# Thirteen of 32 residual additions moved from GpSimd instructions to accumulating DMAs

### What does this kernel compute?

```python
def _L0_conv_ref(x, w1, gamma1, beta1, mean1, var1, w2, gamma2, beta2, mean2, var2):
    out = _conv(bsign(_pad(x)), bsign(w1))
    out = jax.nn.relu(_bn(out, gamma1, beta1, mean1, var1))
    out = _conv(bsign(_pad(out)), bsign(w2))
    out = _bn(out, gamma2, beta2, mean2, var2) + x
    return jax.nn.relu(out)

x = x + _L0_conv_ref(_gn(x), ...)
```

### Which lines change?

For odd images below 27 (1, 3, ..., 25) GpSimd issues one DMA that adds `u` to `xs` in SBUF, in place of four additions. The DMA counts up a semaphore of its own for each slot of `u`, and the store and the residual wait for that one. The DMA is issued when image `i`'s relu is done, in the place of the first two additions.

```diff
+        x_added = [sem(f"x_added{j}") for j in range(BATCH)]
...
+        def by_dma(i):
+
+            return i % 2 == 1 and i < B - TAIL
+
         def added(i):
 
-            return sum(ADDS // HALVES if n >= B - TAIL else ADDS for n in range(i + 1))
+            return sum(0 if by_dma(n) else ADDS // HALVES if n >= B - TAIL else ADDS for n in range(i + 1))
+
+        def wait_added(eng, i):
+
+            if by_dma(i):
+                eng.wait_ge(x_added[i % BATCH], 16 * (i // BATCH + 1))
+            else:
+                eng.wait_ge(out_ready, added(i))
...
             for i in range(B - TAIL):
-                sp.wait_ge(out_ready, added(i))
+                wait_added(sp, i)
                 sp.dma_start(out_dram[i], xs[:, i, :]).then_inc(stored, 16)
...
-                    dve.wait_ge(out_ready, added(i - BATCH))
+                    wait_added(dve, i - BATCH)
...
+                if by_dma(i):
+                    if h0 == 0:
+                        pool.wait_ge(v_ready, i + 1)
+                        pool.dma_start(image(i), u[:, i % BATCH, :], accum_op=ALU.add).then_inc(x_added[i % BATCH], 16)
+                    return
                 if h0 == 0:
                     pool.wait_ge(v_ready, i + 1)
```

### Where does the old version spend its time?

The page is one execution under the profiler, slowest core; times in us unless marked ns, Lnnn a source line. Parts: engine busy times, 40 slices in busy tenths (PEclk is TensorE's granted clock), DMA queues, the critical chain, the costliest instruction groups (busy, mean ns, idle before and its releaser), DMA issues.

```text
span 166.6 us, 2366 instructions
## 1 busy us (share of the span) xinstructions
PE 142.1 (85%) x625; PEld 59.6 (36%) x625; DVE 149.5 (90%) x288; ACT 134.4 (81%) x150; POOL 136.3 (82%) x232
## 2 busy tenths in 40 slices
PE   7566999789999979997999889997999979999500
PEld 2223444243344424442444334442444334444100
DVE  2499999999999999999999999999996999886891
ACT  3247757899979997999889997999799996979640
POOL 1754524953999999999999999999999999999990
PEclk9999999999999999999999999999999999999955
DMA  5999999999997151133233333115123333324388
GB/s 145 323 419 407 393 410 393 377 394 390 333 394 317 76 213 60 75 126 132 120 126 130 126 126 126 72 76 229 47 88 128 126 126 126 130 86 166 150 303 303
DMA packets 10524, 34.49 MB, mean 207 GB/s; under 512 B 1296, under 2 KB 1296, under 8 KB 10512
## 3 DMA queue, kind: packets, MB, share of 16 engines
q1 hardware_dynamic: 10368, 34.35, 53.0%
q10 hardware_dynamic: 144, 0.00, 0.0%
HBM read 17.57 MB, written 16.78 MB: 206 GB/s over the span
## 4 chain that ended last, share of the span: by engine, by line
POOL 50%; DVE 23%; issue 8%; PE 5%; ACT 5%; DMA 4%; DVEq 1%; SPq 1%; POOLq 0%; ACTq 0%
POOL xs L631 39%; DVE bn L331 8%; DVE u L402 4%; DVE diffs L376 4%; DMA xs<-x 4%; POOL rstd L604 3%; PE acc L682 2%; ACT u L301 2%; PE acc L721 2%; POOL gtmp L596 2%; ACT planes L274 1%; ACT planes L259 1%; POOL gtmp L598 1%; PE acc L703 1%; DVE xs L425 1%
## 5 line engine op out<-in xcount | busy, mean ns | idle before, releaser
L631 POOL TENSOR_TENSOR xs<-xs,u 128x256 f32<-128x256 f32 x116 | 99.4, 888 | 2.1 <-ACT u L301 0.7
L721 PE MATMUL acc<-diffs,w_sign 128*128 128x512 bf16 x324 | 80.0, 383 | 3.5 <-DVE diffs L376 2.4
L376 DVE TENSOR_TENSOR diffs<-planes 128x1088 bf16<-128x1088 bf16 x54 | 45.0, 852 | 5.4 <-ACT planes L274 5.4
L703 PE MATMUL acc<-planes,w_sum 128*128 128x512 bf16 x162 | 44.5, 383 | 4.9 <-DVE u L402 4.9
L721 PEld LDWEIGHTS acc<-diffs,w_sign 128*128 128x128 bf16 x324 | 30.8, 97 | 45.6 <-DVE diffs L376 6.4
L331 DVE BATCH_NORM_STATS2 bn<-xs 128x6 f32<-128x512 f32 x64 | 42.7, 678 | 3.6 <-DMA xs<-x 3.6
L402 DVE SCALAR_TENSOR_TENSOR u<-acc,y_scale,xs 128x512 f32<-128x512 f32 x62 | 42.5, 727 | 0.9 <-POOL xs L631 0.7
L301 ACT ACTIVATE u<-u,z_bias,rstd 128x1024 f32<-128x1024 f32 x31 | 38.4, 1239 | 1.6 <-DVE u L402 1.6
L259 ACT ACTIVATE planes<-xs,neg_mean 128x1024 bf16<-128x1024 f32 x32 | 36.8, 1150 | 3.2 <-POOL neg_mean L562 2.4
L274 ACT ACTIVATE planes<-acc,th_bias 128x1024 bf16<-128x1024 f32 x32 | 35.6, 1112 | 4.3 <-PE acc L721 2.1
L287 ACT COPY acc<-acc 128x512 f32<-128x512 f32 x50 | 29.3, 585 | 10.8 <-PE acc L703 10.8
(11 more groups left out here) (59 smaller groups left out, 47.8 us busy)
## 6 DMA issues: line engine op xcount, KB each, us to landing
xs<-x SPq DMA_DIRECT2D x31, 512.0 KB, 5.7
out<-xs SPq DMA_DIRECT2D x27, 512.0 KB, 2.6
out<-xs SPq DMA_DIRECT2D x10, 256.0 KB, 2.3
w_raw<-w SPq DMA_DIRECT2D x2, 384.0 KB, 6.9
xs<-x SPq DMA_DIRECT2D x2, 256.0 KB, 3.1
prm_sb<-prm ACTq DMA_DIRECT2D x1, 4.0 KB, 3.1
```

The source lines that it names most:

```text
L376: nc.vector.tensor_tensor(diffs[l][:, q].rearrange("p e r c -> p e (r c)"), even, odd, ALU.subtract).then_inc(diffs_ready[l], 1)
L631: nc.gpsimd.tensor_tensor(xi, xi, u[:, i % BATCH, half(h, ADDS)], ALU.add).then_inc(out_ready, 1)
L703: ins = nc.tensor.matmul(sums[:, 0, :], w_sum[:, l, k, :], planes[l][:, i % SLOTS[l], EROWS:EROWS + HR, k:k + W], start=(k == 0), stop=(k ...
L721: ins = nc.tensor.matmul(sums[:, e, :], w_sign[:, l, e * KW + k, :], diffs[l][:, q, e, :, k:k + W], start=False, stop=(k == KW - 1), skip_ ...
```

### How long did it take before?

| | before |
|---|---|
| time of the profiled execution | 168.48 us |
| its span | 166.6 us |
| PE busy | 142.1 us (85%) |
| DVE busy | 149.5 us (90%) |
| ACT busy | 134.4 us (81%) |
| POOL busy | 136.3 us (82%) |
| chain that ended last | POOL 50%, DVE 23%, issue 8%, PE 5%, ACT 5%, DMA 4% |
| in the chain, `xs` L631 on POOL | 39% |
| 16 DMA engines, share of the span | 53.0% (hardware queue q1) |

### What did the forecast say?

From 45 to 150 us no engine was idle for long, and VectorE lost about 13 us to GpSimd's additions. 168.0 - 3.0 (loop) - 0.5 (GpSimd's backlog at the end) = 164.5 us, range 161.5 to 168.6.

### What happened to the run time?

The kernel now needs 4.5% less time.

The kernel takes 160.47 us (median of 4 runs, 159.88 to 161.19) against 168.10 us before (167.89 to 168.37): ratio 0.9547, 95% interval 0.9501 to 0.9592. That is 7.6 us faster; 164.5 us was predicted, with 161.5 to 168.6 as the range.

The account below looks back on a forecast made before the run.

Parts of the forecast that it names:

- VectorE gets back four tenths of 13 us, 5 us: From 45 to 150 us, VectorE waits about 13 us for a resource GpSimd's additions hold; 5 us should come back.
- The loop shortens by 3 us of the 5: In the loop, TensorE and ScalarE, 91 to 96 per cent busy, and semaphore coupling let 3 us of VectorE's 5 count.
- GpSimd's backlog at the end adds about 0.5 us: At the kernel's end, GpSimd's additions stand in the chain just before the final residuals; a further gain of about 0.5 us.
- An issue costs GpSimd one to three microseconds: On GpSimd, 13 DMA issues cost 13 to 39 us in all, in exchange for 38 us of additions.
- The transfers are not waited for: DMA engines are busy 0.30 and 0.26; first reader some 20 us later, so no waits, except perhaps during the loads.
- The way to the other side: On GpSimd, differences delay descriptor writing; at 5 us an issue, 27 us more work, some 2 at the end: 170 us; slower 0.20.

### Why was the prediction wrong?

**The main cause.** Before the change GpSimd's line of work was full: it was busy for 28.48 of 30 us, the rest being gaps of at most 0.09 us between its instructions, and four images took exactly as long as its line of work for four images, 18.09 us. About 3.3 us of that were not its own: with VectorE's differences and small sums replaced by single-input instructions its busy time per four images fell from 17.2 to 13.9 us, all additions kept (2.5 us of it in the 16 additions, 884 to 728 ns each), and the kernel took 158.0 us. The change takes eight additions, about 7 us, out of the line per four images and puts two issues of 0.93 us in their place. GpSimd then waits 2.5 us for VectorE in each group of four, the loop goes to VectorE's pace (16.97 us, 29.86 of 30 us busy) and near the end to TensorE's (20.00 of 20 us busy), and the backlog at the end is gone. That taking additions off GpSimd is the cause is shown by leaving the odd images' additions out altogether, without any DMA: 160.2 us. That the full line counted, and not only the time for which GpSimd held VectorE, is what three runs say together. With VectorE's held sums made free and the additions left, the kernel took 167.2 us, though there the differences were held longer in their place. With the even images' additions moved instead, VectorE's two-input instructions took 0.9 us less per four images than with the change, and the beat was 0.3 to 0.7 us longer. With half of the additions gone and the line filled with powers that hold VectorE's differences little, the kernel took 170.8 us; this last run is not a clean one, as said below.

**VectorE gets back four tenths of 13 us, 5 us: near in amount, wrong in kind and in use.** VectorE's differences and small sums had taken 13 us longer than in their free form, and I took four tenths of that (52 of 116 additions are moved) as time that comes back (0.45 x 13 would have been 5.9 us). VectorE's busy time over the span did fall by 5.0 us, 149.5 to 144.5 us. But the differences gave nothing back: they took 6.07 us per four images before and 6.43 us after. What came back in the loop, 1.0 us per four images, is all from the fold's two sums, 682 and 651 ns to 151 and 163 ns. Nor was it the cause of the shorter beat: with just these sums made free the kernel lost it again in the differences (7.48 us per four images) and stayed at 18.0 us.

**The loop shortens by 3 us of the 5: mis-sized.** I let the loop shorten by 5 to 6 us at most, since TensorE and ScalarE were busy for 91 to 96 per cent, and took a part off for the coupling of the engines. Up to image 19 the change brought 4.0 us, from there to image 30 another 2.4 us, 6.4 us in all, of which 1.6 us belong to the backlog of the next step. Between 70 and 130 us TensorE's and ScalarE's shares did go from 91 to 96 per cent up to 96 to 98 per cent; little had to be taken off.

**GpSimd's backlog at the end adds about 0.5 us: the step that failed most.** The chain before had GpSimd's additions without a break from 144.93 to 155.73 us. I gave it about the one wait of a residual for GpSimd that the trace shows, 0.7 us. Moving only the last four of the 13 images, with the beat before them unchanged at 18.1 us, brought 3.8 us of time (4.1 us between the two profiled spans): 1.6 us between the relus of images 19 and 30 (40.4 instead of 42.0 us) and 2.2 us after that (5.8 instead of 8.0 us), where no residual waits for GpSimd and VectorE's own last four additions took 3.2 instead of 4.6 us. So what was summed as 3.0 and 0.5 us was about 3.8 us for each.

**An issue costs GpSimd one to three microseconds: a little under the low end.** It was 0.93 us in the mean. The Trainium skill, in "SBUF — State Buffer", section "SBUF: two separate sides", warns that a GpSimd-issued DMA waits for its descriptors while VectorE runs an operation in its two-port mode, such as an fp32 copy, and takes about 3.1 us instead of 0.62 us. VectorE's differences, with two SBUF inputs, are counted there as meeting only a GpSimd operation that reads SBUF, and no wait of the issues shows here: the 12 issues beside which a difference ran took 0.87 to 0.97 us, and with the even images' additions moved instead, where 11 of 14 issues met no difference, they took 0.88 to 0.95 us, but for the first (1.12 us in both kernels).

**The transfers are not waited for: right.** No residual waited for one in the kernel after, and leaving the 13 transfers and their issues out altogether gave 160.2 us against 160.5 us.

**The way to the other side** (issues of 5 us, because differences keep GpSimd from writing descriptors) did not come: no issue took over 1.12 us. Where the additions stand did not matter either: with the even images taken instead of the odd ones the kernel took 159.9 us.

**What stays open.** How the rest of the kernel was tied to GpSimd's pace before the change is seen only in part. With the fold's sums freed, `neg_mean`, which ScalarE's sign needs, stood 1.2 us behind additions, and the sign began 0.04 us after it; with the powers ScalarE waited 4.9 us for it. In the kernel before, `neg_mean` followed `gstat`, VectorE's group sums, by 0.16 us (94.62 against 94.46 us), each slot of `u` was free at least 4.6 us before its next residual up to image 21, and no wait for GpSimd is seen between 45 and 150 us; what is left for the tie there is that the instructions of the two engines hold each other, which is argued and not shown by a run of its own. How much of the 1.1 us per beat went by each way was not separated. The run with the powers is not a clean refill either: by their rows the powers span 1.26 to 1.83 us (images 9 to 17) where 1.03 us was expected, with them the fold's sums were held again, and `neg_mean` came late. The run in which nothing is held frees both engines at once, so it does not part the full line from the holding. Why the beat with the even images moved is longer than with the odd ones is open as well.

### What carries over to other kernels?

An engine that is busy without a gap can be the bound even if no semaphore wait names it: here time given to its neighbour alone, 1 us in 18, brought next to nothing (167.2 us against 168.0 us). Look at what an engine's backlog does at the end of a kernel on its own; here moving the additions of only the last four of the thirteen images was half of the gain (3.8 of 7.6 us). When two engines lengthen each other's instructions, count the excess on both, since either the offload of one (160.5 us) or the end of the holding (158.0 us) frees the loop.

### What did the runs show of the hardware?

- A VectorE instruction with two SBUF inputs waits for a GpSimd addition that runs, and the next addition waits for it: differences took 700 to 710 ns alone (670 at the least) and up to 1.28 us, 128x4 sums 148 to 165 ns alone and 646 to 690 ns, additions 728 ns alone and mostly about 1.2 us. Two of GpSimd's small instructions lengthen too (650 and 557 ns before, 193 and 198 ns after). `bn_stats` (means of 675 to 678 ns), the residual from PSUM (724 to 730 ns) and small single-input reductions (145 to 173 ns) were nearly the same in all kernels. This is the exclusive lock that the Trainium skill describes in "SBUF — State Buffer", section "SBUF: two separate sides": whoever starts first has the shared port pair for the whole instruction. By that rule a power, which reads SBUF too, should hold a difference as well; in the kernel after, six differences that began 0.20 to 0.24 us before the end of a 1.03 us power took 701 to 712 ns, and one that began 0.87 us before it took 708 ns. The measurement decides here: most of a power's time holds no difference.
- The 13 accumulating DMAs of the kernel after landed after 5.6 us (median, 4.6 to 9.6), stores of the same size after 2.6 us. They took 22.6% of the DMA engines' time for 6.82 MB, the plain transfers 56.1% for 34.35 MB: 3.3% against 1.6% per MB, twice as much.
